# Whole-row loads of the query and key weights, x on another queue, and filler behind the transposes

**Trace summary.** How to read it: one execution, slowest core, us unless ns; L and a number is a source line. 1 busy time by engine, 2 the same in 40 slices (tenths; PEclk the granted TensorE clock), 3 DMA queues, 4 the chain that set the end, 5 groups by cost and what they waited for, 6 DMA issues and landing times.

```text
span 108.4 us, 2450 instructions; the slowest of 8 cores (104.3 to 108.4 us)
## 1 busy us (share of the span) xinstructions
PE 100.2 (92%) x948; PEld 87.2 (80%) x948; DVE 55.4 (51%) x164; ACT 59.8 (55%) x136; POOL 76.3 (70%) x74
## 2 busy tenths in 40 slices
PE   4928999998999999999999799999999999999990
PEld 2418999677889889888786478899999999999990
DVE  0530056699895958966112665557663134412431
ACT  4110009643737769898941488249978667852320
POOL 5300029999799559398999695967939999998200
PEclk9999999999999999999999999999999999999999
DMA  1799999999799953800199960006967800000001
GB/s 50 63 233 365 248 214 258 354 328 314 234 313 340 336 194 81 364 6 0 27 323 292 414 255 0 6 0 197 404 269 221 316 8 0 0 0 0 0 3 48
DMA packets 5565, 19.18 MB, mean 177 GB/s; under 512 B 1073, under 2 KB 2866, under 8 KB 4018
## 3 DMA queue, kind: packets, MB, share of 16 engines
q1 hardware_dynamic: 5410, 19.03, 54.9%
q10 hardware_dynamic: 144, 0.00, 0.1%
HBM read 18.90 MB, written 0.13 MB: 176 GB/s over the span
## 4 chain that ended last, share of the span: by engine, by line
PE 80%; DVE 8%; DMA 7%; issue 1%; ACT 1%; SPq 0%; DVEq 0%
PE ps L956 7%; PE ps L958 7%; DMA wq<-in_wqT 7%; PE ps L957 7%; PE ps L1252 6%; PE ps L1246 6%; PE ps L1247 6%; PE ps L983 6%; PE ps L1028 4%; PE ps L1074 4%; PE ps L997 4%; PE ps L1143 3%; PE ps L1088 3%; PE ps L1262 3%; PE ps L1031 2%; PE ps L1156 2%
## 5 line engine op out<-in xcount | busy, mean ns | idle before, releaser
L505 POOL TENSOR_TENSOR fw_l<-fw_raw,fw_h 128x768 fp32r<-128x768 f32 (+2 forms) x30 | 50.5, 1721 | 7.7 <-ACT fw_h L532 7.6
L532 ACT ACTIVATE fw_h<-fw_raw 128x768 fp32r<-128x768 f32 (+2 forms) x30 | 22.1, 791 | 0.0
L930 DVE TENSOR_TENSOR hT_l<-ps,hT_h 128x384 fp32r<-128x384 f32 (+1 forms) x10 | 5.3, 530 | 16.1 <-ACT hT_h L532 16.1
L1246 PE MATMUL ps<-fw_h,x_h 128*128 128x384 f32 (+1 forms) x38 | 13.4, 354 | 0.0
L1247 PE MATMUL ps<-fw_l,x_h 128*128 128x384 f32 (+1 forms) x38 | 12.6, 332 | 0.0
L570 ACT ACTIVATE ps<-ps,mx 128x257 f32<-128x257 f32 x16 | 7.1, 447 | 5.8 <-DVE mx L764 3.7
L965 PE MATMUL ps<-ident 128*128 128x512 f32 (+3 forms) x20 | 8.8, 555 | 1.6 <-POOL ident L447 1.6
L1252 PE MATMUL ps<-fw_h,x_l 128*128 128x384 f32 (+1 forms) x38 | 9.7, 335 | 0.0
L650 ACT ACTIVATE sg<-ps,lnt 128x384 f32<-128x384 f32 (+1 forms) x10 | 5.5, 554 | 7.1 <-PE ps L1252 7.0
L983 PE MATMUL ps<-xT,wq 128*128 128x128 f32 x32 | 6.4, 392 | 2.4 <-DMA wq<-in_wqT 2.4
L983 PEld LDWEIGHTS ps<-xT,wq 128*128 128x128 f32 x32 | 6.2, 304 | 2.7 <-issue 2.7
(11 more groups left out here) (155 smaller groups left out, 243.8 us busy)
## 6 DMA issues: line engine op xcount, KB each, us to landing
fw_raw<-in_ffn SPq DMA_DIRECT2D x9, 1152.0 KB, 10.4
ct<-in_ctxT SPq DMA_DIRECT2D x4, 258.0 KB, 10.0
wq<-in_wqT SPq DMA_DIRECT2D x2, 512.0 KB, 7.7
wk<-in_wk SPq DMA_DIRECT2D x2, 512.0 KB, 9.5
cn<-in_ctx SPq DMA_DIRECT2D x4, 256.0 KB, 9.3
wv<-in_wvT SPq DMA_DIRECT2D x1, 1024.0 KB, 13.8
wo<-in_woT SPq DMA_DIRECT2D x1, 1024.0 KB, 15.3
lw<-in_lwT SPq DMA_DIRECT2D x1, 1024.0 KB, 17.7
```

The source lines that it names most:

```text
L505: nc.gpsimd.tensor_tensor(fw_l[s][:, w], fw_raw[s][:, w], f32(fw_h[s][:, w]), ALU.subtract).then_inc(fw_low, 1)
L532: return nc.scalar.activation(dst, src, ACT.Identity)
L1246: mm(dst, x3_h[:, kc, :], weights(fw_h, kc), start=kc == 0, stop=False)
```

**Starting point.**

- median of 3 runs: 110.11 us (109.04 to 111.26)
- the profiled execution, its own time: 110.12 us
- its span on the slowest core (core 6): 108.4 us
- spans of cores 0 to 7: 106.2, 106.8, 106.3, 107.3, 108.3, 104.3, 108.4, 105.2 us
- TensorE busy (matmul) on core 6: 100.2 us, 92% of the span
- granted TensorE clock, mean of a core: 0.984 on core 3, 0.999 to 1.000 on the others
- chain that ended last, by engine: TensorE 80%, VectorE 8%, DMA 7%

**Reference program.**

```python
x = x + cross_attention(layernorm(x), ctx, ctx, Wq, bq, Wk, bk, Wv, bv, Wo, bo)   # 16 heads of 64, 257 keys
x = x + linear_attention(layernorm(x), Wq, Wk, Wv, Wo)                            # causal, 16 heads of 16
x = x + experts(layernorm(x), ...)                                                # 8 experts of 352, 2 shared

# cross_attention
q = (queries @ Wq.T + bq).reshape(b, nq, 16, 64)
k = (keys @ Wk.T + bk).reshape(b, nk, 16, 64)
att = softmax(q k^T / 8)
```

**Patch.** x is loaded by ScalarE's queue, as the first thing on it. `wq` and `wk` are each one load of 8 KB per partition, where they were two of 4 KB. `wk` is loaded wholly ahead of the context of batch 0. TensorE runs five filler units behind the transposes of x; it waits for all of `wq`, then makes the queries pair by pair instead of contraction half by half; it waits for all of `wk` before the fold.

```diff
-WARM = {"start": 9, "norm": 8, ...}
+WARM = {"start": 9, "query_weights": 5, "norm": 8, ...}
...
         def _(sp):
-            sp.dma_start(x[:], a["x"]).then_inc(ld["x"], 16)
-            for kc in range(KC):
-                sp.dma_start(wq[:, kc], a["wqT"][:, kc]).then_inc(wq_ld[kc], 16)
-
-            def load_wk(i):
-                w = slice(4 * i, 4 * i + 4)
-                sp.dma_start(wk[:, w], a["wk"][:, w]).then_inc(wk_ld[i], 16)
+            sp.dma_start(wq[:], a["wqT"]).then_inc(ld["wq"], 16)
+            sp.dma_start(wk[:], a["wk"]).then_inc(ld["wk"], 16)
...
-            load_wk(0)
             load_ct(0)
-            load_wk(1)
...
+            act.dma_start(x[:], a["x"]).then_inc(ld["x"], 16)
             act.dma_start(bq_sb[:], a["bq"]).then_inc(ld["bq"], 16)
...
             transpose_rows(ROWS_BANK[0], xn, xn_ready, 0, xT_made)
 
+            keep_warm(WARM["query_weights"], 1)
             pe.wait_ge(xT_ready["scalar"], 1)
             pe.wait_ge(xT_ready["vector"], 1)
-            for kc in range(KC):
-                pe.wait_ge(wq_ld[kc], 16)
-                for hp in range(HP):
+            pe.wait_ge(ld["wq"], 16)
+            for hp in range(HP):
+                for kc in range(KC):
                     ins = mm(ps[:, Q_BANK[hp // 4] + hp % 4, 0:P], wq[:, kc, hp * P:(hp + 1) * P], xT[:, kc, :],
                              start=kc == 0, stop=kc == KC - 1)
-                    if kc == KC - 1 and hp % 4 == 3:
-                        ins.then_inc(q_made, 1)
+                if hp % 4 == 3:
+                    ins.then_inc(q_made, 1)
 
             def fold(g, dt):
                 if dt == 0:
-                    pe.wait_ge(wk_ld[g], 16)
                     pe.wait_ge(q_ready, g + 1)
...
+            pe.wait_ge(ld["wk"], 16)
             for g in range(2):
                 for dt in range(KC):
                     fold(g, dt)
```

More of the change, by code:

```diff
@@ L60 @@
               5: ((8, 1), (8, 2)), 6: ((9, 0), (9, 1)), 7: ((9, 2),)}
-WARM = {"start": 9, "norm": 8, "features": 3, "mask": 1, "divide": 2, "copy": 1, "center": 1}
+WARM = {"start": 9, "query_weights": 5, "norm": 8, "features": 3, "mask": 1, "divide": 2, "copy": 1, "center": 1}
 SOFT_CAP = 40.0
@@ L261, in f32 @@
             return ap.bitcast(F32)
-        ld = {n: sem(f"{n}_loaded") for n in ("x", "bq", "bk", "bv", "bo", "gate", "wv", "wo", "lw")}
-        wq_ld = [sem(f"query_weights_loaded{kc}") for kc in range(KC)]
-        wk_ld = [sem(f"key_weights_loaded{i}") for i in range(2)]
+        ld = {n: sem(f"{n}_loaded") for n in ("x", "wq", "wk", "bq", "bk", "bv", "bo", "gate", "wv", "wo", "lw")}
         ct_ld = [sem(f"context_transposed_loaded{b}") for b in range(NB)]
```

**Predicted.** Query-weight loads and the pace of 32 query matmuls were taken to bound the start. Weights at 9.4 plus 3.8 us gave 13.2; waiting for key weights put the fold near 14.1, 0.9 us earlier: 109.3 us, range 107.6 to 111.4.

**After the run.** The edit cost 3.9% of the run time.

| | before | after |
|---|---|---|
| median of 6 runs | 110.44 us | 114.28 us |
| ratio, after to before | | 1.0392 (95% interval 1.0343 to 1.0441) |
| the profiled execution, its own time | 110.12 us | 114.08 us |
| its span on the slowest core | 108.4 us (core 6) | 112.4 us (core 1) |
| fold starts on the slowest core | 15.02 us | 19.01 us |

The change makes the kernel 3.9% slower. (The ratio is taken without two executions, one of each kernel, in which part of the chip ran at a lower clock.) The forecast was 109.3 us.

What follows compares the result with a forecast made beforehand.

Steps and rivals of the forecast that it cites:

- x lands at its old time: Start of the kernel: the transposes of x were taken to end at 6.2 us, with no term for x's landing.
- slower outcome: Ahead of the fold: filler fails to hold the clock, fold starts at 16.2 us or later, 111.3 us; forecast favoured 2 to 1.
- x shares the engines with the weights: Loads at the start, half the reason for the slower outcome: query weights in at 9.8 us instead of 9.4.
- the filler delays nothing: Behind the transposes (6.2 us): five filler units take 1.2 to 2.3 us and end by 8.5 us, before the query weights land.
- it may spare the low clock: Wait before the queries: filler may avoid TensorE's low level, so queries take 3.8 us instead of 6.4 us.
- the end hangs on the start of the fold: From the fold on: every core needs about 93.4 us, so whatever moves the fold moves the end.
- The whole load of the query weights: Start of the kernel: without x ahead, it may land near 9.4 us, so the matmuls start about 0.8 us later.
- The key weights: Wait before the fold: moved ahead of 258 KB of context, all of them land at 13.0 to 14.2 us instead of 14.4.
- the 14.1 us of the sum: Start of the fold on the slowest core: near 14.1 us, 0.9 us earlier than before.
- The reading of the slow queries as the low level of the clock: Query matmuls: weight loads of 333 against 192 ns, about the ratio of 1.2 and 2.4 GHz, after 2.4 us idle.
- a loss of over 2%: Whole kernel: slower by over 2% was given a chance of 0.07, within 2% 0.77, faster by over 2% 0.16.

**Why the prediction was wrong.**

**The main cause, shown.** The kernel became 3.9% slower (110.44 to 114.28 us) because x went to a second queue, ScalarE's, while a 1 MB load of 8 KB rows ran on the first, SyncE's. The DMA engines moved as many rows of one as of the other, 83 against 85 between 3 and 6 us, so that x got a ninth of the bytes and landed with the query weights, at 9.25 us on the slowest core instead of 3.2 us. With x put back at the head of SyncE's queue, all else as changed, the ratio to the kernel before went from 1.039 to 0.994 (109.29 us); with the weights held back until x was in, x landed at 2.8 to 3.0 us on ScalarE's queue too, and the ratio was 1.014.

**The step that failed: x lands at its old time.** The forecast, 109.3 us, added up the landing of the weights, the filler and the queries. It put the end of the transposes at 6.2 us, as before; x's landing was not a term in it. Measured on the slowest core it is 12.2 us. That is +6.0 us, of which 2.4 us only used up the wait for the weights that had hidden x's path. The contention did stand in the prediction, as half a clause of its slower outcome ("x shares the engines with the weights"), but it was priced on the weights, 0.4 us, and not on x, the smaller load, which lost 6 us.

**Which followed from it: the filler delays nothing.** Five units were put at 1.2 to 2.3 us and within the wait for the weights. They took 2.13 us in the chain, a right size in a wrong place: behind transposes that ended at 12.2 us, with the weights in since 9.1 us. They are not the loss either. With the filler alone taken out of the changed kernel the ratio was 1.038 against 1.039, as the queries then took 5.76 instead of 4.86 us. The remark that it may spare the low clock held only where x came early: with x back at the head of SyncE's queue and the filler kept, the queries took 3.81 us on 14 of 16 cores (two profiles), and with x there and no filler 5.3 to 6.7 us on all eight.

**The other sizes.** That the end hangs on the start of the fold held: 93.4 us from it to the end, before and after. The whole load of the query weights was put at 9.4 us and landed at 9.1 us on the slowest core. The key weights were put at 13.0 to 14.2 us, too late: they were in by 12.1 us on that core. With x back at the head of SyncE's queue and all the rest as changed, the gain was 0.6%, where 0.7% was forecast for the whole. That they are so close is in part luck: the slowest fold started at 12.9 us in one profile of that kernel and at 15.0 us in the other, around the 14.1 us of the sum, and in the first of these the slowest core then needed 94.4 us to the end instead of 93.4, with a granted clock of 0.81 for some 15 us. The reading of the slow queries as the low level of the clock, though the grant read full, fits the other runs (where the grant shows 0.50 the weight loads take the same 333 ns, 1.7 times the 192 ns of the fast ones). The idle stretch in front of the queries doesn't explain them alone: in the kernel before they took 5.75 and 5.82 us on two cores after only 0.65 and 0.77 us of idle, and 3.81 us on another after 1.69 us.

**The slower outcome, mispriced.** It was held half as likely as the forecast and put at 111.3 us, and a loss of over 2% was given a chance of 0.07. It took the low clock and the contention of the loads as costs on the path of the weights. The low clock did come: on four of the eight cores the grant fell to 0.50 (1.2 GHz) between 8 and 10 us, while TensorE waited for x (idle from 5.8 to 11.5 us on the slowest), and stayed there until 15 us or later. But it lay on x's path. There it cost some 2.1 us, an estimate against the kernel with x back on SyncE's queue: 2.34 instead of 1.24 us for the filler and 4.86 instead of 3.81 us for the queries. The kernel before had paid 2.6 us for its slow queries, so this is no part of the loss against it. The chance was too low because nothing in the sum asked what a second queue does to the load on it.

**The shares, by ratio to the kernel before.** x moved alone, beside 4 KB rows: +1.9% (interval 0.9 to 2.9). Whole-row loads alone, x first: +0.8% (0.4 to 1.3). Both, without the filler: +3.8% (2.9 to 4.7). Both with it: +3.9%. Filler and whole rows with x first: -0.6%. The first two sum to 2.7%; the missing 1.1% has the sign of what rows twice as long take from x (6.7 to 9.2 us from issue to landing instead of 5.3 to 6.7), but it lies within the intervals and is not shown by the times.

The Trainium skill's page "DMA: Bandwidth & Descriptors" says, in "Queues, rings and completion order", that each DMA engine goes round-robin between the queues for which it has work, packet by packet. By that rule a short-row load beside a long-row one gets a share by count and not by bytes; the trace agrees, with 83 against 85 packets at 8 KB and 1 KB. The page takes a packet for some 9 to 17 descriptors, typically. Here every packet of the trace is one row, and x has only 128 rows, 8 for each of the 16 engines if they are spread evenly (an estimate); turns of 9 or more would have let x through at the start, but only 89 of its rows were through by 6 us (4 before 3 us and 85 after), and it landed with the last of the query weights. The turns were of few rows, and the measurement decides. The page's section "Issuing engines are not separate DMA queues" has it that loads from ScalarE and SyncE interleave on the same 16 DMA engines, and that a second issuer only saves issuing time. The trace agrees that they interleave. Here the issue of x on SyncE had taken 0.37 us, and moving it to ScalarE brought x in 6.1 us later.

**What to carry to other kernels.**

A second DMA queue was no fast lane here: a small load with short rows that is needed first belongs ahead of the bulk on the same queue, or alone in time, because beside long rows on another queue it came in when they did. Longer rows in the bulk brought it in later still, so two edits that look independent (move the small load, merge the large ones) have to be costed together. When a load is moved, its own landing and everything behind it are terms of the sum. Filler that is to hold TensorE's clock was worth something only where it lay inside a wait; behind work that depends on a load, it moves with that load onto the path.

**What the runs showed of the hardware.**

- ScalarE's queue brought x (128 KB in 1 KB rows) in 2.0 to 2.2 us with the weights held back, in 5.3 to 6.7 us beside 4 KB rows, and in 6.7 to 9.2 us beside 8 KB rows. On SyncE's queue, with the 8 KB rows right behind it, it took 2.1 to 3.2 us.
- A whole load of 1 MB in 8 KB rows took 6.5 to 8.8 us from issue to landing with x beside it, 6.7 to 8.3 us with x just ahead of it, and 5.5 to 7.1 us when it was issued after x had landed. The two halves of the kernel before took 4.5 to 8.1 us, the second half landing at 8.1 to 9.8 us after the start and the whole load, with x ahead, at 7.9 to 9.6 us: the whole is in no later than the second half was, and what is lost is the early start on the first half.
- The granted clock and the length of the weight loads into TensorE (LDWEIGHTS) do not agree on every core. On core 6 of the kernel before, the grant reads 1.00 from 9 to 15 us, yet the weight loads of the queries have a median of 333 ns, where they take 192 ns on core 7. On core 1 of the kernel with the whole-row loads alone, loads of 333 ns go with a grant of 0.50. Their length was the surer sign here; why the grant is not seen on some cores stays open.
- With x first on SyncE's queue, an idle stretch of 2.3 to 3.2 us in front of the queries was followed by the low level on all eight cores without filler. With 1.24 to 1.72 us of filler ahead of it and 0.3 to 1.8 us of idle left, no core of one profile fell to it; in the other profile of that kernel two cores did, after 1.9 and 2.2 us of idle, and a third did not after 2.0 us. With the weights held back until x was in, four of eight cores fell to it in spite of the filler, after 1.9 to 2.6 us of idle, and one did not after 2.2 us.
- In the kernel before, without filler there, the length of the idle stretch alone doesn't sort the cores: the queries took 5.8 us after 0.65 and 0.77 us of idle on cores 1 and 2, 3.8 us after 0.76 and 1.69 us on cores 5 and 7. What does stays open.
